# Rotary attention: query and key stacks by way of DRAM, mixes in two banks

**Trace summary.** How to read it: one execution, slowest core, us unless ns; L and a number is a source line. 1 busy time by engine, 2 the same in 40 slices (tenths; PEclk the granted TensorE clock), 3 DMA queues, 4 the chain that set the end, 5 groups by cost and what they waited for, 6 DMA issues and landing times. The chain is left out here.

```text
span 1874.5 us, 28964 instructions
## 1 busy us (share of the span) xinstructions
PE 1550.0 (83%) x10825; PEld 1034.8 (55%) x10825; DVE 1112.4 (59%) x1928; ACT 860.0 (46%) x1725; POOL 471.5 (25%) x590
## 2 busy tenths in 40 slices
PE   6649999999885779589988699999971899999835
PEld 4337777777772333334446577777741455555523
DVE  5868888894424767422222324343349788888876
ACT  3335654564441445300010144344411899999744
POOL 1699998998505310000000000000003000000000
PEclk8869999998777889789999899999976555555567
DMA  3221233322103320022223301001010000000010
GB/s 104 63 62 29 58 74 80 74 67 57 29 7 51 44 47 3 1 91 86 97 69 112 106 21 33 29 27 33 15 57 0 1 1 1 0 0 0 1 50 23
DMA packets 88873, 79.79 MB, mean 43 GB/s; under 512 B 57311, under 2 KB 71775, under 8 KB 88559
## 3 DMA queue, kind: packets, MB, share of 16 engines
q1 hardware_dynamic: 88271, 78.07, 15.8%
q10 hardware_dynamic: 504, 0.41, 0.2%
HBM read 64.43 MB, written 7.47 MB: 38 GB/s over the span
## 5 line engine op out<-in xcount | busy, mean ns | idle before, releaser
L426 POOL TENSOR_TENSOR a_x_blocks<-a_x_blocks,a_xt_blocks 64x31 f32<-64x31 f32 (+15 forms) x248 | 197.2, 795 | 19.4
L421 POOL TENSOR_TENSOR a_xt_blocks<-a_l_blocks,a_x_blocks 64x31 f32<-64x31 f32 (+15 forms) x248 | 176.4, 711 | 61.9 <-DMA a_l_blocks<-delta_blocks 42.1
L2581 DVE TENSOR_REDUCE e_top<-psum 128x1 f32<-128x1024 f32 x128 | 156.5, 1223 | 29.9 <-PE psum L2390 27.2
L1903 PE MATMUL psum<-c_xw,c_w_qkv 128*128 128x512 f32 x384 | 166.8, 597 | 3.0 <-DVE c_xw L1973 3.0
L2400 PEld LDWEIGHTS psum<-ident_bf,e_e_big 128*128 128x128 bf16 x1024 | 98.8, 141 | 123.9 <-DVE e_e_big L2590 115.0
L2341 POOL MEMSET e_q_int<- 128x2048 bf16 x1 | 1.8, 1804 | 613.5 <-SPq L2337 613.5
L2482 ACT ACTIVATE e_e<-psum,e_bias,e_q_scale 128x1024 f32<-128x1024 f32 x128 | 155.4, 1214 | 1.5 <-DVE e_bias L2585 1.4
L2400 PE MATMUL psum<-ident_bf,e_e_big 128*128 128x128 bf16 x1024 | 132.5, 311 | 13.4 <-DVE e_e_big L2590 11.5
L2390 PE MATMUL psum<-e_k_t,e_q_t 48*128 48x512 bf16 x256 | 131.7, 617 | 7.7 <-ACT e_e L2482 6.6
L2489 ACT COPY e_e_t<-psum 128x1024 bf16<-128x1024 bf16 x128 | 129.6, 1013 | 17.6 <-PE psum L2400 13.1
L1903 PEld LDWEIGHTS psum<-c_xw,c_w_qkv 128*128 128x128 f32 x384 | 73.5, 192 | 96.3 <-issue 92.5
(11 more groups left out here) (419 smaller groups left out, 3221.1 us busy)
## 6 DMA issues: line engine op xcount, KB each, us to landing
a_alpha<-delta_alpha SPq DMA_DIRECT2D x16, 512.0 KB, 5.1
c_mix<-expert_weights SPq DMA_DIRECT2D x16, 512.0 KB, 4.0
c_aw<-expert_weights SPq DMA_DIRECT2D x16, 512.0 KB, 3.8
c_w_qkv<-in_expert_qkv SPq DMA_DIRECT2D x16, 384.0 KB, 4.4
d_w_qkv<-in_heads_qkvo SPq DMA_DIRECT2D x16, 384.0 KB, 3.3
b_stack<-b_parts SPq DMA_DIRECT2D x90, 64.0 KB
a_w_qk<-in_delta_heads SPq DMA_DIRECT2D x8, 256.0 KB, 3.7
a_w_v<-in_delta_heads SPq DMA_DIRECT2D x8, 256.0 KB, 5.9
```

The source lines that it names most:

```text
L421: gp.tensor_tensor(outer[here, 0:below, 0:j + 1], l_blocks[here, j, j + 1:].unsqueeze(2).broadcast_to([LANES, below, j + 1]), x_blocks[her ...
L426: gp.tensor_tensor(x_blocks[here, j + 1:, 0:j + 1], x_blocks[here, j + 1:, 0:j + 1], outer[here, 0:below, 0:j + 1], ALU.subtract).then_inc ...
L1903: mm = nc.tensor.matmul(bank[2 * kind + half][:], w_slot[p][:, kind, ct, :], xw[p][:, ct, cols(half)], start=False, stop=True, skip_group_ ...
L2581: vec.tensor_reduce(top[u % 2][:], psum[:, 2 * (u % 2) * BANK:(2 * (u % 2) + 2) * BANK], AX.X, ALU.max).then_inc(top_ready, 1)
```

**Old kernel.**

- median of 3 runs: 1877.64 us (1874.15 to 1880.1)
- the profiled execution: 1876.44 us
- its span in the profile: 1874.5 us
- mean granted TensorE clock: 0.815
- busy: TensorE / VectorE / ScalarE / GpSimd: 1550.0 / 1112.4 / 860.0 / 471.5 us
- first and last scores for the maxima: 603.3 and 740.8 us
- first and last transposed scores: 627.2 and 761.0 us

**Reference program.**

```python
q = jnp.transpose(apply_cached_rotary_emb(encoding, jnp.transpose(q, (0, 2, 3, 1))), (0, 3, 1, 2))
k = jnp.transpose(apply_cached_rotary_emb(encoding, jnp.transpose(k, (0, 2, 3, 1))), (0, 3, 1, 2))
scores = jnp.einsum('bdhn,bdhm->bhnm', q, k) / np.float32(np.sqrt(HD))
prob = jax.nn.softmax(scores, axis=-1)
x = jnp.einsum('bhnm,bdhm->bdhn', prob, v)
out = jnp.einsum('oi,bin->bon', Wm, x.reshape(b, d_model, n)) + bm[None, :, None]
```

**Patch.** The parts go to an internal DRAM tensor, one slab of 128 channels for each of the six rows of parts, in two copies by the parity of the pair; from there each half of a stack comes back in one DMA, whose 48 rows are each 8 KB in one piece. ScalarE no longer issues any of the first pair's DMAs. GpSimd waits for the writes to DRAM, not for the stack, before it overwrites the parts. The mixes of even and odd batches go to banks 6 and 7.

```diff
-    LOADS = 16 * 2 * len(Q_PARTS)
+    PUTS, LOADS = 16 * 3, 16 * 2
...
-    MIX = 6
...
+        stack_in = [[sem(f"stack{j}_{p}_in") for p in range(PAIRS)] for j in range(2)]
...
+        def mix_bank(b):
+            return 6 + b % 2
...
-        def send(eng, j, p, half, part):
-            for r, which in enumerate((Q_PARTS, K_PARTS)[j]):
-                if which == part:
-                    at = lower(half) + r * D
-                    eng.dma_start(stack[j][at:at + D, p].rearrange("d i b q -> d i (b q)"),
-                                  parts[j][64 * half:64 * (half + 1), part, :]).then_inc(stack_in[j], 16)
...
-                def send_all(j, p, halves):
+                def put(j, p):
+                    if p > 1:
+                        sp.wait_ge(stack_in[j][p - 2], LOADS)
                     for part, done in enumerate((high_done, mid_done, low_done)):
                         sp.wait_ge(done[j], p + 1)
-                        for half in halves:
-                            send(sp, j, p, half, part)
+                        if j == 0:
+                            first = Q_PARTS.index(part)
+                            n = Q_PARTS.count(part)
+                            rows = parts[j][:, part, :].unsqueeze(1).broadcast_to([128, n, WIDE])
+                        else:
+                            n = part + 1
+                            first = (5, 3, 0)[part]
+                            rows = parts[j][:, 0:n, :]
+                        sp.dma_start(stack_dram[j, p % 2, first:first + n].rearrange("r q c -> q r c"), rows
+                                     ).then_inc(put_in[j], 16)
+
+                def load_stack(j, p):
+                    sp.wait_ge(put_in[j], PUTS * (p + 1))
+                    for half in range(2):
+                        at = lower(half)
+                        sp.dma_start(stack[j][at:at + ROWS, p].rearrange("k i b q -> k (i b q)"),
+                                     stack_dram[j, p % 2, :, 64 * half:64 * (half + 1)].rearrange("r (d i) c -> r d (i c)", d=D)).then_inc(stack_in[j][p], 16)
...
-                send_all(1, 0, (0, 1))
-                send_all(0, 0, (0,))
-                send_all(1, 1, (0, 1))
-                send_all(0, 1, (0, 1))
+                for p in range(2):
+                    for j in (1, 0):
+                        put(j, p)
+                    for j in (1, 0):
+                        load_stack(j, p)
                 for b in range(1, B):
                     send_rows(b)
                     if b < 3:
-                        send_all(1, b + 1, (0, 1))
-                        send_all(0, b + 1, (0, 1))
+                        for j in (1, 0):
+                            put(j, b + 1)
+                            load_stack(j, b + 1)
...
-                    pool.wait_ge(stack_in[j], LOADS * p)
+                    pool.wait_ge(put_in[j], PUTS * p)
...
-                            pe.wait_ge(stack_in[j], LOADS * (p + 1))
+                            pe.wait_ge(stack_in[j][p], LOADS)
...
-                            if b > 0:
-                                pe.wait_ge(mix_kept, b)
-                            nc.tensor.matmul(bank[MIX], core.zero_bf[:, 0:128], core.zero_bf[:], start=True, stop=False)
+                            if b > 1:
+                                pe.wait_ge(mix_kept, b - 1)
+                            nc.tensor.matmul(bank[mix_bank(b)], core.zero_bf[:, 0:128], core.zero_bf[:], start=True, stop=False)
...
-                for part, done in enumerate((high_done, mid_done, low_done)):
-                    act.wait_ge(done[0], 1)
-                    send(act, 0, 0, 1, part)
...
+    rotary_stack = nc.dram_tensor("rotary_stack", [2, 2, 6, 128, 512], BF16).ap()
```

More of the change, by code:

```diff
@@ L1146, in issue, with rotary_cross_attention @@
         sp.dma_start(self.sign[:], d["rotary_sign"]).then_inc(self.loaded, 16)
-def rotary_cross_attention(core, loads):
+def rotary_cross_attention(core, loads, stack_dram):
     nc = core.nc
@@ L1202, in rotary_cross_attention @@
             sem(n) for n in ("q_made", "k_made", "v_made", "q_read", "k_read", "v_read", "k_turned"))
-        rotated, high_done, rest_done, mid_done, low_done, stack_in = (
-            two(n) for n in ("rotated", "high_done", "rest_done", "mid_done", "low_done", "stack_in"))
+        rotated, high_done, rest_done, mid_done, low_done, put_in = (
+            two(n) for n in ("rotated", "high_done", "rest_done", "mid_done", "low_done", "put_in"))
+        stack_in = [[sem(f"stack{j}_{p}_in") for p in range(PAIRS)] for j in range(2)]
         s_made, top_ready, top_high, top_low, top_turned, neg_kept, rows_in, st_made, exp_done, mixed = (
@@ L1405, in mix @@
                             o = 128 * j + 32 * q
-                            mm = nc.tensor.matmul(bank[MIX][32 * q:32 * (q + 1), kind * P:(kind + 1) * P],
+                            mm = nc.tensor.matmul(bank[mix_bank(b)][32 * q:32 * (q + 1), kind * P:(kind + 1) * P],
                                                   ones if kind else pad[:, o:o + 32], probs[:, (4 * n + q) % 8, m, :],
@@ L1528, in keep_mix @@
                         act.wait_ge(att_ready, b)
-                    nc.scalar.copy(mixes[:].rearrange("p k q -> p (k q)"), bank[MIX]).then_inc(mix_kept, 1)
+                    nc.scalar.copy(mixes[:].rearrange("p k q -> p (k q)"), bank[mix_bank(b)]).then_inc(mix_kept, 1)
                 entry.root_on_scalar(act)
@@ L2924, in decoder @@
             core.end_stage()
-            rotary_cross_attention(core, rotary)
+            rotary_cross_attention(core, rotary, rotary_stack)
             core.end_stage()
```

**Estimate beforehand.** The prediction took TensorE's waits at the rotary stage's start and in its first three batches as what the change shortens: 7 + 4 + 2 = 13 us, 1877.6 - 13 = 1865 us, between 1854 and 1879 us.

**Effect.** The edit cost 0.84% of the run time.

| | before | after |
|---|---|---|
| median (5 runs each) | 1874.15 us | 1890.21 us |
| the profiled execution / its span | 1876.44 / 1874.5 us | 1886.89 / 1885.1 us |
| the stage's first matmul | 570.96 us | 574.21 us |
| first scores, counted from it | 32.4 us | 30.3 us |
| TensorE's wait for the rows of batch 2 | 7.9 us | 8.5 us |

The change made the kernel slower: the ratio is 1.0084, with a 95% interval of 1.0057 to 1.011.

What follows compares the result with a forecast made beforehand.

Steps and rivals of the forecast that it cites:

- The old copies are slow because each writes eight partitions, and writes to DRAM from 128 partitions are faster: Rotary stage's start: the first pair's writes, spread evenly, reach an estimated 144 GB/s and take 11 us, until about 591 us.
- ScalarE, freed from issuing DMAs, lets the second pair's projections go earlier: Before the first scores: ScalarE's normalization, idle 4.5 us behind its DMAs, comes sooner, so projections won't hold scores back.
- The reads take 4 to 5 us, and scores begin 7 us earlier: Rotary stage's start: reads take 4 to 5 us, partly overlapping the writes; scores begin near 596 us, gaining 7 us.
- The rows of batch 2 come 4 us earlier, since SyncE issues ten DMAs instead of 24: Batch 2's negated maxima: fewer issues ahead shorten TensorE's 7.9 us wait; 4 us counted, as SyncE stands still for two writes.
- Two mix banks give 2 us: Mixes in the rotary stage: two banks remove most of TensorE's 1.8 us wait for the copy out; counted as 2 us.
- The strongest way to the slower side: If writes land no faster than the old copies (25 us) and reads follow (5 us): 1886 us; slower given 0.11.

**Why the prediction was wrong.**

The forecast was 1865 us, faster; measured were 1890 us, 0.8% slower than before. **The main cause is the shape of the reads back from DRAM.** Their source is 6 by 8 pieces of 8 KB, and with it they kept 0.38 of the DMA engines' time busy at 113 GB/s. With the DRAM tensor laid out so that the source is one dimension of 48 such pieces, the share was 1.06 to 1.12 at 168 GB/s, and the kernel took 1868.7 us, 21.5 us less than with the change. With that same layout padded, so that the source is again 6 by 8 pieces, share and rate were back at 0.34 to 0.37 and 106 to 107 GB/s, and the time at 1888.8 us. The single packets of the traces bear it out: while reads ran alone, six packets were under way with the two slow layouts and sixteen or a little more with the fast one. The Trainium skill, page DMA: Bandwidth & Descriptors, section Why a DMA increments its semaphore by 16 and not by 1, says that a copy runs on the largest number of engines up to 16 that divides the outermost dimension of both sides. That gives 6 of 16 for the change's reads and 16 for 48 rows; the traces agree, with 0.38 against 6/16 and over 1.0 against 16/16. For the old copies to eight partitions it gives 8 of 16, where the trace of before shows shares of 0.52 to 0.58, a little over one half.

Step by step:

- *The old copies are slow because each writes eight partitions, and writes to DRAM from 128 partitions are faster.* The second half was right, and better than forecast (why the old copies are slow was not tested by itself): 144 GB/s was the estimate, with the first pair's writes in at about 591 us; they ran at 270 GB/s and were in by the time their reads were issued, 588 to 591.5 us.
- *ScalarE, freed from issuing DMAs, lets the second pair's projections go earlier.* This was right: TensorE had done all its work ahead of the first scores 15.8 us into the stage, against 22.2 us before. It gained nothing by itself, as TensorE then waited 14.5 us for the reads instead of 10.2 us for the copies.
- *The reads take 4 to 5 us, and scores begin 7 us earlier.* **This step failed.** From the first read's issue at 588.4 us to the first scores at 604.5 us it took 16 us. No row of the trace stood behind 4 to 5 us, which for 1.57 MB would be 310 to 390 GB/s, and the step did not ask over how many engines the pieces of 8 KB spread. Nor does any run show such a rate for reads: with the outer dimension of 48 they moved 168 GB/s, and from their first issue to the first scores it still took 12 us. Counted from the stage's first matmul, scores began 30.3 us in, against 32.4 us before: 2 us, and in another run with the same code up to there it was 32.1 us, so that even this gain is within scatter.
- *The rows of batch 2 come 4 us earlier, since SyncE issues ten DMAs instead of 24.* **This failed too.** TensorE's wait grew from 7.9 to 8.5 us, and a new wait of 7.4 us came up for batch 3. SyncE stood still between each stack's writes and its reads, and the query stack's writes queued behind the key stack's slow reads: 8.5 us went by between the end of their issue and the next read, and where each pair had twelve writes, it was 6.6 us behind slow reads and 3.8 us behind fast ones. So the rows left 8.5 us after their maxima, behind yet another slow read. Sending these rows ahead of the query stack's read, with the reads as slow as ever, took the time to 1873.4 us, 16.8 us less than with the change. So most of the 21.5 us that the slow reads cost came through what waits behind them.
- *Two mix banks give 2 us.* At the full clock a batch did take 0.3 us less, 15.7 instead of 16.0 us, and TensorE's waits for the copy, 1.8 us in all before, were gone from the trace, but the term did not show in the time: with the banks alone the kernel took 1878.6 us, 1.0015 of before (0.9993 to 1.0036). In its one profile every later batch ran at a mean granted clock of 0.90 and took 17.1 us. That the clock took the gain in the other executions too is not shown.
- *The strongest way to the slower side* was named with 1886 us, near the measured 1890 us, but with another mechanism, so the nearness is luck: it had the writes as slow as the old copies. Doubled traffic was not the cause, as the run with a source of 48 rows moves as many bytes and is faster than before.

With the fast reads the gain over before was still 5.4 us and not 13 us: the first scores came 4.2 us earlier, not 7 us, the wait for the rows of batch 2 fell by 4.9 us, near the 4 us that were counted on, and the banks gave nothing that could be measured. Why reads with all engines busy stop at 168 GB/s was not tried.

**What to carry to other kernels.**

Look at the outer dimension of both sides of a DMA, not only at the size of its pieces: if the DMA share stays near a simple fraction such as 6/16 while the queue is full, suspect that the copy is confined to that many engines, and try a layout that merges the outer dimensions. Here that gave 21.5 us. Before a direct copy is replaced by a round trip, look at what stands behind it in the same queue and in the issuing engine's order; small, urgent transfers belong ahead of the bulk, or of a wait for it, which alone gave 16.8 us here. A gain of some tenths of a microsecond in each batch should be weighed against how far batches differ by TensorE's clock in the same trace.

**What the runs showed of the hardware.**

- Reads of DRAM in pieces of 8 KB into 48 partitions moved 113 GB/s at a share of 0.38 and 168 GB/s at 1.06 to 1.12: engines up from 6 to 16, by the share and the packets under way, gave 1.5 times the rate, not 2.7 times. A packet of 8 KB took 0.43 us on average with six under way and 0.85 us with sixteen.
- Writes from 128 partitions in pieces of 1 KB went faster than either, at 270 GB/s and a share of 0.81.
- Four small DMAs of 4 KB each, issued 1.5 us behind two slow reads of 384 KB, let TensorE go on 9 us after their issue began (686.6 to 695.8 us).
- Batches of equal work ran at a mean granted clock of 1.00 (2.4 GHz) or 0.90 (partly 1.2 GHz), at 15.7 to 16.0 against 16.7 to 17.2 us; in the kernel before both kinds lay next to each other. What set the one or the other was not found.
